# Spectral mixture-of-experts layer: channel-contiguous y modes, stored by Pool, and image tiles loaded on two DMA queues

**Trace summary.** One profiled execution on the slowest core, in us unless ns is written; L12 is line 12 of the kernel. 1 busy time (PEld: TensorE's weight loads), 2 busy tenths in 40 slices (PEclk: granted clock), 3 DMA queues, 4 the chain that ended last, 5 costly groups with the idle time before them and its releaser, 6 DMA issues.

```text
span 1818.4 us, 39699 instructions
## 1 busy us (share of the span) xinstructions
PE 1548.8 (85%) x15696; PEld 607.7 (33%) x15696; DVE 1510.8 (83%) x1662; ACT 1301.7 (72%) x1479; POOL 436.4 (24%) x367
## 2 busy tenths in 40 slices
PE   4889898898577899899889988988998898889885
PEld 2444444444232233233323323332332333233211
DVE  3566655666357999999999999999999999999998
ACT  2454444545256888888888888888888888788786
POOL 2022022221122133233223322322331331233100
PEclk8999999999899999999999999999999999999998
DMA  9998799875980776377377637636763773677034
GB/s 215 220 235 214 196 247 245 232 202 139 211 193 4 169 176 145 74 180 171 70 161 177 153 73 181 163 77 155 176 161 73 167 176 77 141 184 166 4 94 116
DMA packets 100569, 282.20 MB, mean 155 GB/s; under 512 B 22488, under 2 KB 22816, under 8 KB 98384
## 3 DMA queue, kind: packets, MB, share of 16 engines
q1 hardware_dynamic: 92192, 256.06, 60.3%
q0 software_dynamic: 8240, 24.20, 4.7%
HBM read 179.56 MB, written 100.66 MB: 154 GB/s over the span
## 4 chain that ended last, share of the span: by engine, by line
DVE 28%; issue 15%; DMA 15%; PE 9%; ACT 6%; SPq 1%; POOL 1%; DVEq 0%; ACTq 0%; POOLq 0%
DVE big_h L935 24%; DMA big_h<-x 8%; DMA out<-big_h 7%; PE ps L579 5%; ACT y_buf L690 5%; DVE big_h L917 2%; PE ps L543 2%; PE ps L554 1%; POOL gt L759 1%; ACT big_f L681 1%; SPq L351 1%; SPq L369 1%; PE ps L521 0%; DVE cmp_b L961 0%; DVE cmp_a L962 0%
## 5 line engine op out<-in xcount | busy, mean ns | idle before, releaser
L935 DVE SCALAR_TENSOR_TENSOR big_h<-y_buf,gate,big_h 128x2048 f32<-128x2048 f32 x288 | 688.8, 2392 | 17.4 <-DVE big_h L935 0.5
L690 ACT ACTIVATE y_buf<-ps,w_sel 128x1024 f32<-128x1024 f32 x576 | 612.3, 1110 | 68.7 <-DVE big_h L935 48.0
L579 PE MATMUL ps<-big_f,w_sel 64*64 64x512 f32 x4608 | 587.7, 605 | 60.6 <-ACT y_buf L690 58.2
L751 POOL COPY g_row<-g_all 128x256 f32<-128x256 f32 x192 | 292.9, 1528 | 689.3 <-PE ps L543 562.6
L690 ACT ACTIVATE y_buf<-ps,w_cols 128x1024 f32<-128x1024 f32 x288 | 309.2, 1111 | 71.7 <-DVE big_h L935 45.5
L579 PE MATMUL ps<-big_f,w_sh 64*64 64x512 f32 x2304 | 310.1, 635 | 57.6 <-ACT y_buf L690 56.5
L935 DVE SCALAR_TENSOR_TENSOR big_h<-y_buf,big_h 128x2048 f32<-128x2048 f32 x144 | 330.9, 2298 | 11.7 <-ACT y_buf L690 5.8
L579 PEld LDWEIGHTS ps<-big_f,w_sel 64*64 64x64 f32 x4608 | 151.2, 132 | 457.1 <-ACT y_buf L690 321.4
L917 DVE SCALAR_TENSOR_TENSOR big_h<-big_h,gt,ps 128x768 f32<-128x768 f32 x192 | 193.1, 1006 | 45.6 <-PE ps L543 31.7
L681 ACT ACTIVATE big_f<-ps,gt 128x1024 f32<-128x1024 f32 x144 | 160.5, 1115 | 77.4 <-PE ps L554 76.8
L798 DVE CUSTOM_DVE_ANT_0 big_h<-big_h 128x576 f32<-128x576 f32 x256 | 177.9, 754 | 42.5 <-DMA big_h<-x 37.6
(11 more groups left out here) (151 smaller groups left out, 737.6 us busy)
## 6 DMA issues: line engine op xcount, KB each, us to landing
big_h<-x SPq DMA_DIRECT2D x224, 576.0 KB, 7.4
out<-big_h SPq DMA_DIRECT2D x144, 512.0 KB, 5.4
g_all<-g_scratch SPq DMA_DIRECT2D x32, 768.0 KB, 10.8
g_scratch<-g_all POOLq DMA_DIRECT2D x112, 192.0 KB, 8.5
big_h<-x SPq DMA_DIRECT2D x48, 384.0 KB, 5.2
g_scratch<-big_h SPq DMA_DIRECT2D x16, 192.0 KB, 3.9
w_sel<-p_experts SPq DMA_DIRECT2D x32, 32.5 KB, 1.7
y_buf<-k_ws POOLq DMA_DIRECT2D x1, 512.0 KB, 11.5
```

The source lines that it names most:

```text
L579: i = mm(ps[to, 2 * c + q, :], w[rows, :], big_f[rows, v * PAIR + p * BANK:v * PAIR + (p + 1) * BANK], start=True, stop=True)
L690: a(y_buf[m % YBUFS][:, :, c, :], ps[:, 2 * c:2 * c + 2, :], ACT.Gelu, bias=bias).then_inc(s_gelu, 1)
L751: nc.gpsimd.tensor_copy(g_row[:, u % 2], g_y[:, :, u * UROW:(u + 1) * UROW]).then_inc(s_grow, 1)
L935: stt(hv, y_buf[m % YBUFS].rearrange("p q j n -> p q (j n)"), 0.5 if i < SBLOCKS else gate[:, k:k + 1], hv, MUL, ADD)\
```

**Starting point.**

| What | Value |
| --- | --- |
| Median of 3 runs | 1824.56 us (1822.68 to 1827.53) |
| Profiled execution, own time | 1820.26 us |
| Its span in the trace | 1818.4 us |
| Busy: PE, DVE, ACT, POOL | 85%, 83%, 72%, 24% of the span |
| DMA queue q1 (hardware) | 256.06 MB, 60.3% of 16 engines' span |
| DMA queue q0 (software, issued by Pool) | 24.20 MB, 4.7% of 16 engines' span |
| Store of y results by Pool | 112 transfers of 192 KB, 8.5 us from issue to landing (median) |
| Load of image tiles by SyncE | 7.4 us from issue to landing (median) |

**Computes.**

```python
h = group_norm(x, gn1_w, gn1_b)
f = rfft2(h)[:32, :32]                         # 32 x 32 low modes of 192 x 97
f = complex_mlp(f, w1, b1, w2, b2)             # per mode, block diagonal over channels
h = irfft2(f, s=(192, 192)) + h                # all other modes are zero
h = h + x
r = h
feats = gelu(conv1x1(group_norm(h, gn2_w, gn2_b), fe_w, fe_b))
out = mean(gelu(conv1x1(feats, shared_w[s], shared_b[s])) for s in range(2))
gate = softmax_of_top4(scores(feats.mean((2, 3))))        # 16 experts
out += sum(gate[e] * gelu(conv1x1(feats, expert_w[e], expert_b[e])) for e in top4)
return out + r
```

**Patch.** The y results are computed and kept with the channels innermost: the inverse along y takes the constant as weights and 512 columns of modes as the moving operand, in six steps where there were eight, and the scratch is laid out as mode row, y, channel. `srows` then takes its weights out of `g_all` itself, and Pool's copies to `g_row` go. Pool stores all images' y results, the last one's too, in 12 transfers of 256 KB per image (16 of 192 KB before); one contiguous run in DRAM is 256 bytes (384 before). The image tiles' lower 64 partitions are loaded by SyncE as before, the upper 64 by Pool, each with its own semaphores. Pool's order of work in the spectral stage becomes: tiles 0 to 2, first root, the wait for the stores of the image before, tiles 3 to 5, second root, stores with tiles 6 and 7 between them.

```diff
+GY = 64
+GSTEPS = H // GY * 2
+GSTORES = GSTEPS * 2 * 16
...
-    ix = np.concatenate([ix[0::2], ix[1::2]]).reshape(KR, W)
+    ix = ix.reshape(2, 8, 2, 2, W).transpose(3, 0, 2, 1, 4).reshape(KR, W)
...
-        g_dram = nc.dram_tensor("g_scratch", [B, 2, KR, C, HH], F32, kind="Internal").ap()
+        g_dram = nc.dram_tensor("g_scratch", [B, KR, H, C], F32, kind="Internal").ap()
...
-        g_all = sb("g_all", [P, C, HH])
-        g_row = sb("g_row", [P, 2, 2, UROW, C])
+        g_all = sb("g_all", [P, HH, C])
...
-        def store_g(eng, b, source, stored):
-
-            for half in range(2):
-                eng.wait_ge(s_gw, OPEN + b * 8 + half * 4 + 4)
-                for u, rows in enumerate(halves):
-                    for odd in range(2):
-                        for h in range(2):
-                            m = odd * MODES + u * 16 + half * 8
-                            eng.dma_start(g_dram[bass.ds(b, 1), h, m:m + 8].rearrange("b m c y -> (b c) m y"),
-                                          source[rows, odd * 8 + half * 4:odd * 8 + half * 4 + 4, :, h * HH:(h + 1) * HH]
-                                          .rearrange("p n r y -> p (n r) y")).then_inc(stored[half], 16)
...
-                    for k, rows in enumerate(halves):
-                        sp.dma_start(big_h[rows, s * XT:(s + 1) * XT].rearrange("p (c n) -> p c n", c=CG // 2),
-                                     x_y[bass.ds(r * SLOTS + s, 1), k].rearrange("q p c n -> (q p) c n")).then_inc(s_xt[s], 16)
+                    sp.dma_start(big_h[0:YP, s * XT:(s + 1) * XT].rearrange("p (c n) -> p c n", c=CG // 2),
+                                 x_y[bass.ds(r * SLOTS + s, 1), 0].rearrange("q p c n -> (q p) c n")).then_inc(s_xt[s], 16)
...
-                c = slice(part * C // 2, (part + 1) * C // 2)
-                for h in range(2):
-                    sp.dma_start(g_all[h * KR:(h + 1) * KR, c], g_dram[bass.ds(b, 1), h, :, c].rearrange("b m c y -> (b m) c y"))\
-                      .then_inc(s_gall, 16)
+                for h, rows in enumerate(halves):
+                    y = h * HH + part * QROW
+                    sp.dma_start(g_all[rows, part * QROW:(part + 1) * QROW].rearrange("p y c -> p (y c)"),
+                                 g_dram[b, :, y:y + QROW].rearrange("m y c -> m (y c)")).then_inc(s_gall, 16)
...
-            store_g(sp, B - 1, g_last, s_glast)
-            for part in range(2):
-                sp.wait_ge(s_glast[part], 8 * 16)
+            sp.wait_ge(s_glast, GSTORES)
...
-                    sp.wait_ge(s_grow, (b + 1) * UNITS)
+                    sp.wait_ge(s_srow, OPEN + (b + 1) * UNITS)
...
-                pe.wait_ge(s_xt[s], (b * 2 + q // SLOTS + 1) * 32)
+                pe.wait_ge(s_xt[s], (b * 2 + q // SLOTS + 1) * 16)
+                alone(pe)
+                pe.wait_ge(s_xu[s], (b * 2 + q // SLOTS + 1) * 16)
+                alone(pe)
...
-                    for u, to in enumerate(halves):
-                        for odd, r in enumerate(halves):
-                            i = mm(ps[to, 4 + 2 * (g % 2) + odd, 0:2 * H], st_v[r, u * 8 + g, :], con["iy"][r, :],
-                                   start=True, stop=True)
+                    y, n = g // 2 * GY, g % 2 * BANK
+                    for ri, to in enumerate(halves):
+                        for odd, k in enumerate(halves):
+                            i = mm(ps[to, 4 + 2 * (g % 2) + odd, :], con["iy"][k, ri * H + y:ri * H + y + GY],
+                                   st_modes[k, n:n + BANK], start=True, stop=True)
...
-                pe.wait_ge(s_grow, b * UNITS + u + 1)
+                if u == 0:
+                    pe.wait_ge(s_gall, (b + 1) * 64)
...
-                            i = mm(ps[to, 4 + q, r * W:(r + 1) * W], g_row[k, u % 2, p, r, :], con["ix"][k, :], start=True, stop=True)
+                            i = mm(ps[to, 4 + q, r * W:(r + 1) * W], g_all[k, p * QROW + u * UROW + r, :], con["ix"][k, :], start=True, stop=True)
...
                 if tiles:
-                    act.wait_ge(s_gfree, OPEN + b)
-                for g in range(8):
+                    act.wait_ge(s_gfree, b + 1)
+                for g in range(GSTEPS):
                     if g == 1:
                         tile(6)
                         tile(7)
                         tile(8)
...
         @block.gpsimd
         def _(pool):
+            def upper(b, q):
+
+                s = q % SLOTS
+                pool.dma_start(big_h[YP:P, s * XT:(s + 1) * XT].rearrange("p (c n) -> p c n", c=CG // 2),
+                               x_y[bass.ds(b * NG + q, 1), 1].rearrange("q p c n -> (q p) c n")).then_inc(s_xu[s], 16)
+
+            def used(b, q):
+
+                pool.wait_ge(s_f1, OPEN + b * NG + q + 1)
+                alone(pool)
+                pool.wait_ge(s_square, OPEN + b * NG + q + 1)
+                alone(pool)
+
+            for q in range(SLOTS):
+                upper(0, q)
             for name, t in par.items():
                 pool.dma_start(t[:, :], d["p_" + name]).then_inc(s_const, 16)
             for name, t in con.items():
...
             pool.dma_start(wgt_x, d["k_wx"]).then_inc(s_const, 16)
             nc.gpsimd.memset(twos[:, :], 2.0)
             nc.gpsimd.memset(mhalf[:, :], -0.5).then_inc(s_half, 1)
-            pool.sem_inc(s_gfree, OPEN)
             pool.wait_ge(s_half, 1)
+            for q in range(SLOTS):
+                used(0, q)
+                upper(0, q + SLOTS)
+            for q in range(SLOTS):
+                used(0, q + SLOTS)
+                upper(1, q)
 
             pool.wait_ge(s_bnvar, 1)
             nc.gpsimd.tensor_tensor(bn[:, 8:10], bn[:, 6:8], mhalf[:, :], ALU.pow).then_inc(s_bnrstd, 1)
 
-            def modes(b, store):
+            def modes(b, source, stored, first=False, tiles=True, more=True):
+                def tile(q):
+                    if not tiles:
+                        return
+                    used(b + 1, q)
+                    if q < SLOTS:
+                        upper(b + 1, q + SLOTS)
+                    elif more:
+                        upper(b + 2, q - SLOTS)
+
+                for q in range(3):
+                    tile(q)
                 pool.wait_ge(s_var, 2 * b + 1)
                 nc.gpsimd.tensor_tensor(st[:, 6:7], st[:, 5:6], mhalf[:, 0:1], ALU.pow).then_inc(s_rstd, 1)
+                if not first:
+                    pool.wait_ge(s_gst, b * GSTORES)
+                pool.sem_inc(s_gfree, 1)
+                for q in range(3, 6):
+                    tile(q)
                 pool.wait_ge(s_var, 2 * b + 2)
                 nc.gpsimd.tensor_tensor(st[:, 25:26], st[:, 24:25], mhalf[:, 0:1], ALU.pow).then_inc(s_rstd, 1)
-                if store:
-                    store_g(pool, b, g_st, s_gst)
-
-            with pool.Fori(0, B - 1) as b:
-                modes(b, True)
-                for half in range(2):
-                    pool.wait_ge(s_gst[half], (b + 1) * 8 * 16)
-                pool.sem_inc(s_gfree, 1)
-            modes(B - 1, False)
-
-
-            g_y = g_all[:, :, :].rearrange("p c (a y) -> p a y c", a=2)
-
-            def rows(b, u):
-                pool.wait_ge(s_srow, OPEN + b * UNITS + u - 1)
-                nc.gpsimd.tensor_copy(g_row[:, u % 2], g_y[:, :, u * UROW:(u + 1) * UROW]).then_inc(s_grow, 1)
+                for g in range(GSTEPS):
+                    if g == 1:
+                        tile(6)
+                        tile(7)
+                    y, m = g // 2 * GY, g % 2 * 16
+                    pool.wait_ge(s_gw, OPEN + b * GSTEPS + g + 1)
+                    for ri, rows in enumerate(halves):
+                        pool.dma_start(g_dram[bass.ds(b, 1), ri * MODES + m:ri * MODES + m + 16, y:y + GY].rearrange("b m y c -> (b y) m c"),
+                                       source[rows, g].rearrange("p (m c) -> p m c", c=C)).then_inc(stored, 16)
+
+            modes(0, g_st, s_gst, first=True)
+            with pool.Fori(1, B - 2) as b:
+                modes(b, g_st, s_gst)
+            modes(B - 2, g_st, s_gst, more=False)
+            modes(B - 1, g_last, s_glast, tiles=False)
+
 
             for b in range(B):
-                pool.wait_ge(s_gall, (b + 1) * 64)
-                for u in range(UNITS):
-                    rows(b, u)
-
                 pool.wait_ge(s_expo, 2 * b + 1)
                 nc.gpsimd.tensor_tensor(gt[:, 13:14], twos[:, 0:1], gt[:, 3:4], ALU.pow).then_inc(s_pow, 1)
                 pool.wait_ge(s_expo, 2 * b + 2)
...
             def squares(b, q):
 
                 s = q % SLOTS
-                dve.wait_ge(s_xt[s], (b * 2 + q // SLOTS + 1) * 32)
+                dve.wait_ge(s_xt[s], (b * 2 + q // SLOTS + 1) * 16)
+                alone(dve)
+                dve.wait_ge(s_xu[s], (b * 2 + q // SLOTS + 1) * 16)
+                alone(dve)
                 dve.wait_ge(s_square, OPEN + b * NG + q - 1)
                 for c in range(CG // 2):
                     n = q * (CG // 2) + c
```

(32 more changed lines are left out.)

**Effect.** Faster: a run takes 2.3% less time than it did.

| | Before | After |
| --- | --- | --- |
| Median | 1826.05 us (4 runs, 1822.68 to 1828.92) | 1783.32 us (4 runs, 1781.37 to 1784.92) |
| Profiled execution, own time and span | 1820.26 us, 1818.4 us | 1783.97 us, 1782.4 us |

The ratio is 0.9766, 95% interval 0.9745 to 0.9787: the kernel is 42.7 us faster by the medians. The profiled executions lie only 36.0 us apart by their spans, because that of before (1820.26 us) was quicker than all four in the table. The traces divide these 36.0 us.

What follows compares the result with a forecast made beforehand. It took TensorE (87 of 100 us) and the DMA engines (85%) as nearly full in the spectral stage, VectorE as the bound behind it. 1824.6 - 18 (spectral stage) - 10 (copies) gave about 1797 us, 8 in 10 between 1772 and 1822.

Steps and rivals of the forecast that it cites:

- The late root: Spectral stage: Pool's first root waited for the previous batch's stores, losing 4.7 us per batch; computing it earlier recovers that.
- The new wait in front of the root: Spectral stage: Pool now waits for tile 2's first transform and issues a load before the root, put at 2 us.
- Splitting the loads gives nothing by itself: Spectral stage: image loads over two queues gain nothing by themselves, the DMA engines being nearly full (85%, 223 GB/s).
- Extra semaphore steps and fewer steps along y cancel: Spectral stage: added semaphore steps and the cut from eight steps to six about cancel.
- Pool's row copies slow VectorE's additions: Block stage: gated additions take 2399 ns beside copies, 2351 almost without; 12 us over 252 additions, 10 counted.
- A slower time by the stores' shorter runs: Stores' runs shrink from 384 to 256 bytes; if queue time doubled, 12 us more per batch, ending near 1845 us; slower 0.12.
- the term of the spectral stage: Spectral stage: 4.7 us less 2 us leaves some 2.7 us per batch, 18 us over six or seven batches.

**Why the kernel got faster, and what of the prediction held.**

The main cause is the order of Pool's work in the spectral stage. Pool computed the first group norm's reciprocal root of an image only after the stores of the image before had landed, and VectorE and then TensorE stood waiting for it. With nothing changed but that order, the old kernel went from 1823.5 to 1785.6 us, 37.9 us less. On the new layout, with all tiles loaded by SyncE, the same exchange was worth 45.1 us (1814.4 to 1769.3 us). Built up in that way, the change is 9.1 us less for layout, steps and copies, 45.1 us less for the order, and 14.1 us more for the split of the loads, together 40.2 us; the 42.7 measured differ from it only by the kernel before, which took 1826.1 us beside the changed kernel and 1823.5 us beside the others. The parts are no fixed prices: with the order changed first, the order gives 37.9 us, and layout, steps and copies 16.4.

- **The late root: right in mechanism, mis-sized.** The prediction took what VectorE waited for the root, 4.7 us an image, as the time lost to it. With the order alone changed, an image of the loop took 50.0 us in place of 56.1 (the prediction reckoned with 58), so 6.1 us. It counted the wait, and left out that TensorE's clock is low behind it. In one image before, the granted clock was 0.58 behind the wait, near the 1.2 GHz level. The four matmuls of the first mode layer took 3.5 us on the mean instead of 2.0, 1.6 us an image by the unrounded sums, and the transform behind them 0.5 us more. The wait itself gave 4.0 us, as TensorE's went from 5.1 to 1.1 us. The Trainium skill, "TensorE: Matmul & The Clock Gate", section "What's actually happening", says that the array's clock is throttled by default and that activity releases it; these traces agree, with 0.58 after 4.33 us of idle time and 1.00 after 1.06 us.
- **The new wait in front of the root: right in mechanism, its size in part by luck.** The prediction gave 2 us an image for Pool's wait for tile 2 and its load ahead of the root. With the roots moved ahead of those tiles the changed kernel took 1768.6 us, 14.7 us less, and with all tiles loaded by SyncE 1769.3 us, 14.1 us less: 2.0 to 2.1 us for each of seven images. That the sizes agree is in part luck. By the traces an image of the loop went from 52.5 us to 49.6 in both, 2.9 us. TensorE's wait for the first root is 1.7 us of it (3.0 to 1.3 us), and the clock behind that wait 1.3 us (the four matmuls took 2.9 us on the mean instead of 2.0, the transform 2.6 instead of 2.2). These make up the whole, so the second root, behind tile 5, which the prediction didn't mention, cost nothing that shows, though VectorE waited 1.2 us an image for it instead of 0.7.
- **Splitting the loads gives nothing by itself: right, for a wrong reason.** Loads split over two queues with the roots first, and all loads on SyncE's queue, take the same time within 0.7 us. The prediction's reason was that the DMA engines were nearly full, at a share of 85% and 223 GB/s. They had room: with all loads on SyncE's queue they moved 255 GB/s, at 98%, once TensorE waited less, and still no engine waited for a tile in the loop's images. They followed the engines, and did not lead them. The Trainium skill, "DMA: Bandwidth & Descriptors", section "Issuing engines are not separate DMA queues", says that transfers started by different engines run on the same 16 DMA engines, and that only the time to start them is saved; these runs agree.
- **Extra semaphore steps and fewer steps along y cancel: not contradicted, not separated.** With layout, steps and copies changed and order and queue as before, the spectral stage ended at 490.9 us where it ended at 489.0. Under the new order, layout and steps together gave 0.4 us an image in the loop (50.0 to 49.6 us).
- **Pool's row copies slow VectorE's additions: right.** Forecast 10 us, of 12 at most. With the copies put back under the same waits but read by nothing, the kernel took 12.7 us more by the medians, and the stage behind the spectral one 10.3 us more by the traces (1330.0 and 1319.7 us; the other kernels took 1329 to 1331 us there with the copies and 1320 to 1322 without). The gated addition took 2399 ns on the mean instead of 2348. Additions that read PSUM for one operand did not change (1006 and 1008 ns). The Trainium skill, "GPSIMD Engine Reference", section "1. Specifications", says that Pool shares its SBUF interfaces with VectorE and contends with instructions that have two SBUF inputs; both numbers agree.
- **A slower time by the stores' shorter runs: did not come.** The stores in runs of 256 bytes did not take twice as long: with all tiles loaded by SyncE, 256 KB landed in 8.3 us where 192 KB had taken 8.5 us (medians). In the changed kernel, where the same queue carries half of the loads, they took 10.0 us, and Pool did not wait for them. With the old order and all tiles loaded by SyncE they were waited for a little longer than before, 68.8 us in six images against 61.3, which the new order takes off the path.

The forecast of 1797 us lay 14 us over the 1783 us measured. By the two traces the term of the spectral stage was too small: 26.3 us came where 18 were forecast, and 9.7 behind it where 10 were. In the loop an image saved 3.6 us and not 2.7: 2.1 by TensorE's shorter wait, 0.8 by the clock behind it, which no term of the sum held, and 0.7 that was not traced to a cause. The last image saved 4.6 us. A further 6.7 us of the 42.7 lie between the medians and not between the traced executions, and no trace divides them.

**What to carry to other kernels.**

A small result that another engine needs must not stand behind a long wait in its producer's queue: the chain of such waits (Pool for a store, VectorE for Pool, TensorE for VectorE) prices it, and work that is moved onto that queue, such as loads, goes behind the result and not in front of it. To a wait of TensorE add what its next matmuls lose at the lower clock, read from the busy time of the same instructions where they run without the wait. A DMA share of 85% says nothing of a limit as long as nobody waits for the data: here the same stage later ran at 98%.

**What the runs showed of the hardware.**

- TensorE's wait ahead of the first mode layer, cut from 5.1 to 1.1 us, gave 6.1 us an image: behind the longer wait the four 512-column matmuls took 3.5 us instead of 2.0, and in one image the granted clock was 0.58 over the matmuls, 0.85 over the transform behind them and 1.00 behind that. In the changed kernel waits of 2.85 to 3.01 us left the same four matmuls at anything from 1.98 to 3.56 us.
- A copy on Pool that began inside an addition of VectorE with two operands in SBUF ended 0.47 to 0.52 us after that addition, in all 173 cases, and did not lengthen that addition. A copy beside no such addition took 0.61 to 0.65 us. An addition that began while a copy ran took 2.52 to 2.56 us in 76 of 77 cases; without copies none took over 2.36 us. So Pool waited for VectorE's instruction to end, and VectorE lost about 0.2 us in each of 76 additions.
- In the spectral stage the DMA engines moved 255 GB/s from 150 to 350 us with the loads on SyncE's queue and the stores on the software queue (192 and 63 GB/s), and 252 GB/s with half of the loads on the software queue too and the roots first (94 and 158 GB/s).
